# Casting the feed-forward weights to bf16 once, ahead of the layers, in an eight-core transformer kernel

## The diff under test

A new step list `em_wcast` runs once, after the loadback and before layer 0. It copies w1 and w2 of both layers, in pieces of 128 x 256, through SBUF into bf16 tensors in device memory: GpSimd loads, ScalarE copies to bf16, GpSimd stores. F then loads bf16 weights from those tensors straight into its weight tiles, all issued by SyncE; the staging buffers and VectorE's casts in F are gone, and the bias loads move from GpSimd to SyncE.

```diff
+        self.w1bf = [nc.dram_tensor(f"w1bf{l}", [D, 2 * HID], BF16, kind="Internal").ap() for l in range(2)]
+        self.w2bf = [nc.dram_tensor(f"w2bf{l}", [HID, D], BF16, kind="Internal").ap() for l in range(2)]
...
                         d(eng.dma_start(
-                            out=wstf[:, 0:cw],
-                            in_=G[f"w1_{l}"][dc * 128:(dc + 1) * 128,
+                            out=w1a[dc][:, ci * 128:ci * 128 + cw],
+                            in_=self.w1bf[l][dc * 128:(dc + 1) * 128,
                                              c0:c0 + cw]))
...
-                    S.step("sync" if dc % 2 == 0 else "gpsimd", emlw,
-                           reads=[f"wstf_r{wp}"],
-                           writes=[f"wstf{wp}"], n_dma=2,
+                    S.step("sync", emlw, reads=[("w1bf", l)],
+                           writes=[("w1", dc, ci)], n_dma=2,
...
-                    S.step("vector", emcw, reads=[f"wstf{wp}"],
-                           writes=[("w1", dc, ci), f"wstf_r{wp}"],
...
-                self.dma("gpsimd", wstf[0:cw, 0:1024],
-                         G[f"w2_{l}"][c0:c0 + cw, 0:1024],
-                         [f"wstf_r{wp}"], [f"wstf{wp}"],
+                self.dma("sync", w2q[ci][0:cw, :],
+                         self.w2bf[l][c0:c0 + cw, 0:1024],
+                         [("w2bf", l)], [("w2q", ci)],
...
+    def em_wcast(self):
+        wcf = [sb(f"wcf{i}", [128, 256], F32) for i in range(2)]
+        wcb = [sb(f"wcb{i}", [128, 256], BF16) for i in range(2)]
+        def chunk(src, dst, r0, rw, o, ww, okey, tag):
+            wp = par[0]
+            par[0] ^= 1
+            self.dma("gpsimd", wcf[wp][0:rw, 0:ww], src[r0:r0 + rw, o:o + ww],
+                     [], [("wcf", wp)], tag=f"wci{tag}")
+            def emc(eng, d, wp=wp, rw=rw, ww=ww):
+                return eng.copy(out=wcb[wp][0:rw, 0:ww], in_=wcf[wp][0:rw, 0:ww])
+            S.step("scalar", emc, reads=[("wcf", wp)], writes=[("wcb", wp)], tag=f"wcc{tag}")
+            self.dma("gpsimd", dst[r0:r0 + rw, o:o + ww], wcb[wp][0:rw, 0:ww],
+                     [("wcb", wp)], [okey], tag=f"wco{tag}")
+        for l in range(2):
+            for r in range(8):
+                for o in range(0, 2 * HID, 256):
+                    ww = min(256, 2 * HID - o)
+                    chunk(G[f"w1_{l}"], self.w1bf[l], r * 128, 128, o, ww, ("w1bf", l), ...)
+            for r0 in range(0, HID, 128):
+                rw = min(128, HID - r0)
+                for o in range(0, 1024, 256):
+                    chunk(G[f"w2_{l}"], self.w2bf[l], r0, rw, o, 256, ("w2bf", l), ...)
...
     B.em_loadback()
     B.S.barrier()
+    B.em_wcast()
```

More of the change, by code:

```diff
@@ L282, in _declare_dram @@
         self.hbspill = nc.dram_tensor("hbs", [D, HB], BF16, kind="Internal").ap()
+        self.w1bf = [nc.dram_tensor(f"w1bf{l}", [D, 2 * HID], BF16,
+                                    kind="Internal").ap() for l in range(2)]
+        self.w2bf = [nc.dram_tensor(f"w2bf{l}", [HID, D], BF16,
+                                    kind="Internal").ap() for l in range(2)]
         self.y = nc.dram_tensor("y", [D, TOK], F32, kind="ExternalOutput").ap()
@@ L1760, in em_ffn @@
         bg = [sbq(f"F{l}_bg{i}", [128, 1], F32) for i in range(6)]
-        wstf2 = [sbq(f"F{l}_wst{i}", [128, 1024], F32) for i in range(2)]
         gl2 = [sbq(f"F{l}_gl{i}", [128, 512], BF16) for i in range(2)]
-        wpar = [0]
         pendF = [None]
@@ L1770, in em_ffn, with emlw @@
                 for dc in range(8):
-                    wp = wpar[0]; wpar[0] ^= 1
-                    wstf = wstf2[wp]
-                    def emlw(eng, d, dc=dc, c0=c0, cw=cw, wstf=wstf):
+                    def emlw(eng, d, dc=dc, c0=c0, cw=cw, ci=ci):
                         d(eng.dma_start(
-                            out=wstf[:, 0:cw],
-                            in_=G[f"w1_{l}"][dc * 128:(dc + 1) * 128,
+                            out=w1a[dc][:, ci * 128:ci * 128 + cw],
+                            in_=self.w1bf[l][dc * 128:(dc + 1) * 128,
                                              c0:c0 + cw]))
                         d(eng.dma_start(
-                            out=wstf[:, 512:512 + cw],
-                            in_=G[f"w1_{l}"][dc * 128:(dc + 1) * 128,
+                            out=w1g[dc][:, ci * 128:ci * 128 + cw],
+                            in_=self.w1bf[l][dc * 128:(dc + 1) * 128,
                                              HID + c0:HID + c0 + cw]))
                         return None
-                    S.step("sync" if dc % 2 == 0 else "gpsimd", emlw,
-                           reads=[f"wstf_r{wp}"],
-                           writes=[f"wstf{wp}"], n_dma=2,
+                    S.step("sync", emlw, reads=[("w1bf", l)],
+                           writes=[("w1", dc, ci)], n_dma=2,
                            tag=f"F{l}.w1l{qi}.{ci}.{dc}")
[L1789 to L1795, removed]
-                    S.step("vector", emcw, reads=[f"wstf{wp}"],
-                           writes=[("w1", dc, ci), f"wstf_r{wp}"],
-                           tag=f"F{l}.w1c{qi}.{ci}.{dc}")
             for ci, (c0, cw) in enumerate(quarter):
-                wp = wpar[0]; wpar[0] ^= 1
-                wstf = wstf2[wp]
                 def emld(eng, d, ci=ci, c0=c0, cw=cw):
@@ L1808, in emld @@
                     return None
-                S.step("gpsimd", emld, reads=[("b1r", ci)],
+                S.step("sync", emld, reads=[("b1r", ci)],
                        writes=[("b1", ci)], n_dma=2, tag=f"F{l}.bl{qi}.{ci}")
-                self.dma("gpsimd", wstf[0:cw, 0:1024],
-                         G[f"w2_{l}"][c0:c0 + cw, 0:1024],
-                         [f"wstf_r{wp}"], [f"wstf{wp}"],
+                self.dma("sync", w2q[ci][0:cw, :],
+                         self.w2bf[l][c0:c0 + cw, 0:1024],
+                         [("w2bf", l)], [("w2q", ci)],
                          tag=f"F{l}.w2l{qi}.{ci}")
[L1816 to L1821, removed]
             for (tr0, tw) in ftiles:
@@ L1962, in em_loadback @@
                      [], [f"hb{c}"], tag=f"lbh{c}")
+    def em_wcast(self):
+        nc, es, S, G = self.nc, self.es, self.S, self.G
+        sb = lambda n, sh, dt: es.enter_context(nc.sbuf_tensor(n, sh, dt))
+        wcf = [sb(f"wcf{i}", [128, 256], F32) for i in range(2)]
+        wcb = [sb(f"wcb{i}", [128, 256], BF16) for i in range(2)]
+        par = [0]
+        def chunk(src, dst, r0, rw, o, ww, okey, tag):
+            wp = par[0]
+            par[0] ^= 1
+            self.dma("gpsimd", wcf[wp][0:rw, 0:ww],
+                     src[r0:r0 + rw, o:o + ww],
+                     [], [("wcf", wp)], tag=f"wci{tag}")
+            def emc(eng, d, wp=wp, rw=rw, ww=ww):
+                return eng.copy(out=wcb[wp][0:rw, 0:ww],
+                                in_=wcf[wp][0:rw, 0:ww])
+            S.step("scalar", emc, reads=[("wcf", wp)],
+                   writes=[("wcb", wp)], tag=f"wcc{tag}")
+            self.dma("gpsimd", dst[r0:r0 + rw, o:o + ww],
+                     wcb[wp][0:rw, 0:ww], [("wcb", wp)], [okey],
+                     tag=f"wco{tag}")
+        for l in range(2):
+            for r in range(8):
+                for o in range(0, 2 * HID, 256):
+                    ww = min(256, 2 * HID - o)
+                    chunk(G[f"w1_{l}"], self.w1bf[l], r * 128, 128, o, ww,
+                          ("w1bf", l), f"1.{l}.{r}.{o}")
+            for r0 in range(0, HID, 128):
+                rw = min(128, HID - r0)
+                for o in range(0, 1024, 256):
+                    chunk(G[f"w2_{l}"], self.w2bf[l], r0, rw, o, 256,
+                          ("w2bf", l), f"2.{l}.{r0}.{o}")
     def em_finale(self):
```

## The computation

```python
h = (h - mu) / jnp.sqrt(var + 1e-05) * lg + lb
h = h @ w1 + b1
a, g = jnp.split(h, 2, axis=-1)
h = a * jax.nn.gelu(g, approximate=False)
x = x + h @ w2 + b2
```

## The kernel as it stood

| | before |
|---|---|
| time, median of 2 runs | 9700.1 us (9654.41 to 9745.79) |
| time of the profiled execution | 9694.43 us |
| span of its slowest core | 9692.9 us |
| TensorE matmul busy | 5703.6 us (59%) |
| VectorE busy | 2287.8 us (24%) |
| ScalarE busy | 2401.1 us (25%) |
| GpSimd busy | 476.4 us (5%) |
| read from HBM, written | 215.74 MB, 27.26 MB |
| share of weight staging transfers (F_wst<-w) in the chain that ended last | 5% |

### Its profile

One profiled execution on the slowest core, in us unless ns is written; L12 is line 12 of the kernel. 1 busy time (PEld: TensorE's weight loads), 2 busy tenths in 40 slices (PEclk: granted clock), 3 DMA queues, 4 the chain that ended last, 5 costly groups with the idle time before them and its releaser, 6 DMA issues.

```text
span 9692.9 us, 61843 instructions; the slowest of 8 cores (9617.4 to 9692.9 us)
## 1 busy us (share of the span) xinstructions
PE 5703.6 (59%) x16902; PEld 1889.4 (19%) x16902; DVE 2287.8 (24%) x5001; ACT 2401.1 (25%) x3216; POOL 476.4 (5%) x898
## 2 busy tenths in 40 slices
PE   5545668585969969815356642665544466256552
PEld 2211112111212212101113311232211133022220
DVE  1402221222221111112232233222222222322223
ACT  1013335353535535402114420000011134100001
POOL 1110000000000000000000001001100000011110
PEclk9765555555555555555565555887775555577775
DMA  3211000001000000020000001001100000011112
GB/s 102 99 68 47 26 23 5 25 2 29 2 28 3 2 29 2 9 86 0 21 9 14 6 4 39 16 24 33 28 20 18 9 13 6 18 33 30 33 27 70
DMA packets 161280, 255.98 MB, mean 26 GB/s; under 512 B 37852, under 2 KB 100324, under 8 KB 159928
## 3 DMA queue, kind: packets, MB, share of 16 engines
q0 software_dynamic: 51008, 149.16, 5.2%
q1 hardware_dynamic: 109944, 102.86, 3.9%
HBM read 215.74 MB, written 27.26 MB: 25 GB/s over the span
## 4 chain that ended last, share of the span: by engine, by line
PE 51%; DMA 14%; DVE 14%; ACT 10%; issue 8%; POOL 2%; DVEq 1%; ACTq 0%; SPq 0%; POOLq 0%
PE psQK L825 9%; PE psAVb L897 5%; DMA F_wst<-w 5%; PE psAVa L897 4%; PE psQK L1833 4%; PE psQK L1848 4%; PE psQK L1267 3%; DMA A_xqs<-xq 3%; PE psQK L1895 3%; PE psQK L664 3%; DVE psQK L850 2%; ACT A_expb L870 2%; PE psAVb L1576 2%; PE psQK L728 1%; PE psAVb L1534 1%
## 5 line engine op out<-in xcount | busy, mean ns | idle before, releaser
L825 PE MATMUL psQK<-A_qh,A_K 64*128 64x512 bf16 x2240 | 1091.7, 621 | 264.1 <-DVE rb_scr L1125 210.0
L870 ACT ACTIVATE A_expb<-psQK,okbandc 128x1536 bf16<-128x1536 f32 (+2 forms) x592 | 837.3, 1415 | 874.2 <-PE psQK L825 456.0
L1833 PE MATMUL psQK<-F_h,F_w1a 128*128 128x512 bf16 (+2 forms) x1760 | 446.3, 403 | 788.5 <-DVE F_h L1874 545.7
L897 PE MATMUL psAVa<-A_expb,A_V 128*65 128x512 bf16 x1120 | 555.8, 630 | 131.3 <-ACT A_expb L870 82.1
L897 PE MATMUL psAVb<-A_expb,A_V 128*65 128x512 bf16 x1120 | 554.2, 628 | 112.7 <-ACT A_expb L870 110.8
L1864 ACT ACTIVATE F_gl<-psQK,F_bg 128x512 bf16<-128x512 f32 (+2 forms) x220 | 146.6, 667 | 1860.1 <-PE psQK L1848 1235.6
L1267 PE MATMUL psQK<-B_ct,B_wqk 128*128 128x512 bf16 (+2 forms) x768 | 314.5, 589 | 477.3 <-DVE B_ct L380 477.3
L850 DVE TENSOR_TENSOR psQK<-psQK,mtri1c 128x512 f32<-128x512 f32 x448 | 290.6, 694 | 1155.8 <-PE psQK L825 1155.8
L870 ACT ACTIVATE A_expb<-psQK,zcol 128x1536 bf16<-128x1536 f32 (+1 forms) x240 | 335.9, 1400 | 574.0 <-DVE psQK L850 244.2
L1848 PE MATMUL psQK<-F_h,F_w1g 128*128 128x512 bf16 (+2 forms) x1760 | 431.2, 392 | 0.0
L825 PEld LDWEIGHTS psQK<-A_qh,A_K 64*128 64x128 bf16 x2240 | 202.0, 119 | 1124.7 <-issue 1124.4
(11 more groups left out here) (238 smaller groups left out, 6052.7 us busy)
## 6 DMA issues: line engine op xcount, KB each, us to landing
A_xs<-xk POOLq DMA_DIRECT2D x128, 256.0 KB, 4.5
A_xqs<-xq POOLq DMA_DIRECT2D x98, 256.0 KB, 3.0
F_wst<-w POOLq DMA_DIRECT2D x336, 64.0 KB, 2.3
F_wst<-w SPq DMA_DIRECT2D x336, 64.0 KB, 2.0
F_wst<-w POOLq DMA_DIRECT2D x42, 512.0 KB, 4.2
A_xs<-xq POOLq DMA_DIRECT2D x56, 256.0 KB, 4.1
xpos<-rb_scr POOLq DMA_DIRECT2D x32, 256.0 KB, 2.9
x_own<-xpos SPq DMA_DIRECT2D x16, 512.0 KB, 5.7
```

The costliest lines, as they stand in the source:

```text
L825: ii = eng.matmul(self.psQK[:, (base + i) * 512: (base + i + 1) * 512], Kt[hp][64 * side:64 * side + 64, kt * 128:(kt + 1) * 128], qh[hp][ ...
L870: ii = eng.activation(out=expb[par][:, a * 512:bnd * 512], in_=self.psQK[:, (base + a) * 512: (base + bnd) * 512], func=AF.Exp, scale=0.12 ...
L897: ii = eng.matmul(ps[0:65, :], Vt[:, kt * 1040 + (2 * hp + side) * 65: kt * 1040 + (2 * hp + side) * 65 + 65], expb[par][:, i * 512: (i + ...
L1833: ii = eng.matmul(self.bank(bka)[0:cw, 0:tw], w1a[dc][:, ci * 128:ci * 128 + cw], hbuf[dc][:, hofs:hofs + tw], start=(dc == 0), stop=(dc = ...
```

## Measured

Change in run time: +15.6%.

| | before | after |
|---|---|---|
| time, median | 9740.47 us (9653.21 to 9827.3, 10 runs) | 11231.45 us (11162.11 to 11300.01, 11 runs) |
| ratio to before | | 1.1556, 95% interval 1.1508 to 1.1603 |
| span of the profiled execution, slowest core | 9692.9 us | 11239.4 us |
| read from HBM, written | 215.74 MB, 27.26 MB | 249.28 MB, 60.81 MB |

The kernel became 15.6% slower; the forecast was 10810 us with 11200 us as its upper end. In some executions the cores of one half of the chip show a lower granted clock and take longer, and the ratio leaves these out, so it is not exactly the quotient of the two medians.

What follows compares the result with a forecast made beforehand. The prediction took a serial chain of 528 chunks, issued by GpSimd, as the added cost: 9700 us before, plus 1870 net for the chain, minus 760 saved in the feed-forward stage, gives 10810 us, between 10450 and 11200.

Steps and rivals of the forecast that it cites:

- What the feed-forward part gives back: At changes of quarter in the feed-forward stage: about 95 us saved in each of 8 quarters, 760 us.
- What covers part of the chain: Before ScalarE's first projection epilogue: only the stretch from 4248.08 to 4325.9 us hides conversion work, 78 us.
- the length of one link: In the conversion: store issue, load, copy and handoff sum to 3.7 us (3.2 to 4.3), times 528 is 1950 us.
- The load: In one conversion link: 2.42 us from the load's issue to the engine that reads it.
- The handoff to GpSimd: In one conversion link: handing back to GpSimd takes about 0.35 us.
- The copy itself: In one conversion link: copying 256 columns takes 0.38 us, from 0.586 for 512.
- The rival: In the conversion: chunks pipeline, load against store, at about 1.5 us each, giving 9650 us; chance of within 2% 0.03.
- Who is held: Ahead of layer 0: ScalarE's queue holds all copies before its first projection epilogue; a later barrier also waits for GpSimd.

## Looking back

### Why the direction was right and the size was not

**The main cause.** The change puts a serial chain of 528 small conversions ahead of layer 0, with TensorE idle. In the changed kernel it runs for 2343 us, and TensorE's longest wait in B0, the projections that come first in the layer, is 2261.4 us. Adding it alone to the kernel before cost 2241 us. It is latency and order, not bytes: with the next load issued ahead of the store, the same bytes took 2.59 us a piece in place of 4.44, and the kernel 10221.12 in place of 11231.45 us; with half as many pieces of twice the width it took 10202.34 us. The Trainium skill, page "DMA: Bandwidth & Descriptors", section "Anatomy of one DMA — SWDGE (gpsimd) path", says that a semaphore wait happens on the issuing sequencer before dispatch; the trace agrees, GpSimd sits 3.32 us in front of a store with the next load not yet issued. The Trainium skill, the same page, section "Rules for kernel authors", advises to issue a transfer early and to wait on it late; the run with the next load issued ahead of the store agrees, at 10221.12 us.

**What the feed-forward part gives back** was forecast as 95 us for each of 8 quarters (a quarter is a fourth of a layer's hidden columns, whose weights are loaded together), 760 us. It is 714 us between the two profiles. The mechanism was right: the stretch at the change of quarter that the forecast was read from fell from 118.17 to 17.45 us, 100.7 us. Over all 8 quarters the stretches from the last product before the load to the third chunk gave back 743 us (862.9 us before, 119.7 after), 93 each: about 102 where a quarter has six chunks and 84 where it has five, so it was partly luck that one of six, with a pause guessed too long, came near the mean. The flow of products between them took 26 us more (1399.4 us before, 1425.3 after; the granted clock in layer 1 was 0.79 to 0.91 before and 0.77 to 0.84 after). That is no effect that a run shows of the change: with the conversion alone added, the same feed-forward code as before took 1360.4 us for the same products.

**What covers part of the chain**, the first B0 loads, during which ScalarE is not wanted, was put at 78 us. The chain took 2343 us and moved ScalarE's first B0 epilogue by 2261: 82 us. Right.

**The step that failed is the length of one link** (issue of the store, load, copy, handoff back to GpSimd), put at 3.7 us, with 3.2 to 4.3 as its bounds. It measured 4.44. The shortfall, 0.74 x 528 = 391 us, is nearly the whole distance of 421 us between 10810 and 11231; the 46 us too much in the feed-forward term are the next part (between the profiles the kernel became 1546.5 us longer, where 1110 were forecast, and the two parts make up this distance of 436.5 within 1 us). Two of the link's four parts were off:

1. The load. 2.42 us, read from a transfer of 64 KB, stood for one of 128 KB. Measured 2.84 us from issue to the copy. The page before already held the sizes on either side, 64 KB at 2.3 and 256 KB at 3.0 us to landing, so 128 KB could have been put between them. In the changed kernel (KB each, median us to landing):

```profile
wcf<-w POOLq DMA_DIRECT2D x504, 128.0 KB, 2.6
...
wcf<-w POOLq DMA_DIRECT2D x24, 42.0 KB, 2.1
```

and with pieces of 512 columns:

```profile
rb_scr<-w POOLq DMA_DIRECT2D x122, 256.0 KB, 3.1
```

2. The handoff to GpSimd. 0.35 us was read as the gap between VectorE's last cast and GpSimd's next issue in the old weight load. It is 0.61 us after ScalarE's copy, and 0.61 us after VectorE's when VectorE did the copies. The old row was misread: two loads alternated, SyncE's and GpSimd's, and the casts of both came back to back, so the gap was counted from the wrong pair. The kernel before, timeline of VectorE in that load, and GpSimd's semaphore waits in front of its issue (how many, ns each, start of the first and the last):

```profile
6304.57 0.22 DVE L1793 CAST F_w1g<-F_wst 128x128 bf16<-128x128 f32 x1
...
6304.84 0.22 DVE L1793 CAST F_w1g<-F_wst 128x128 bf16<-128x128 f32 x1
6305.18 0.33 SPq L1775 DMA_DIRECT2D F_wst<-w  x1
```

```profile
L224 POOLq EVENT_SEMAPHORE  x2: 17/17/17, 6304.8 to 6304.9; - x2
```

GpSimd's issue followed at 6305.40. From the end of the second pair (6305.06) that is 0.34 us; from the end of the first (6304.79) it is 0.61. GpSimd's waits were through at 6304.90, while the second pair still ran, so it was the first pair that released GpSimd; the second released SyncE, whose issue started 0.12 us behind it. Where only one group of casts comes before the issue, nothing can be mixed up, and the kernel before had such a place, in phase A:

```profile
198.70 2.77 DVE L640 CAST A_xbr<-A_xs 128x512 bf16<-128x512 f32 x8 [21.52 <-PE psQK L664]
...
202.09 1.06 POOL L630 DMA_DIRECT2D A_xs<-xk  x2 [20.06 <-DVE A_xbr L640]
```

198.70 + 2.77 = 201.47, and 202.09 is 0.62 later. The copy itself, put at 0.38, took 0.40 us. With both parts right the link is 0.54 + 2.84 + 0.40 + 0.61 = 4.39 us, and the sum 9700 + 528 x 4.39 - 78 - 760 = 11180 us. The remaining 0.05 us of the mean are links longer than the one shown. The bounds of 3.2 to 4.3 us did not hold 4.44, because both errors went the same way and each had come from a single row.

**The rival**, pieces that pipeline at 1.5 us, did not come about. Even with the load ahead of the store a piece takes 2.59 us: there each store waits for the landing of the one before, since all stores of one weight name one resource. Whether it would fall further with a resource for each piece was not tried.

**Who is held.** The forecast had ScalarE's queue hold B0 back. In the changed kernel TensorE waited 2261.4 us for ScalarE's first epilogue; with the copies on VectorE it waited 2448.5 us for VectorE's B0 tiles instead (187.4 us of this it waits in the kernel before too), and the kernel took 11210.74 us. The queue that holds the copies is the gate.

### What to carry to other kernels

Work that is done once in place of repeatedly still has to be priced by how it is issued: count the links of its chain, write down every issue, landing, copy and handoff of one link at its own size, and multiply. A link that is multiplied by 528 deserves two independent rows for each part, since 0.1 us is 53 us here. And look at which engine queues the new steps stand in front of: an otherwise idle engine that does a conversion in order holds back all that it does later, while the loads that were made cheaper saved some 700 us, nearly all of it pauses at the changes of quarter.

### What the runs showed of the hardware

- From the end of a copy to the start of GpSimd's transfer issue that waits for it: 0.61 us, after ScalarE and after VectorE alike. GpSimd's semaphore waits are through after 0.11 us of it; 0.5 us pass between them and the issue. With the load ahead of the store, where the landing of a transfer released GpSimd, the issue started 0.54 us after that landing. SyncE's issue started 0.12 us after the casts that it waited for in the kernel before.
- A load issued by GpSimd in this kernel lands 2.1 us after its issue with 42 KB, 2.6 with 128 KB and 3.1 with 256 KB. The Trainium skill, page "DMA: Bandwidth & Descriptors", section "Anatomy of one DMA — SWDGE (gpsimd) path", gives about 2.0 us fixed plus bytes over 436 KB per us, which would be, as an estimate, 2.1, 2.3 and 2.6 us: at 42 KB the trace agrees, but here the part that grows with size is about twice as large (0.5 us from 128 to 256 KB, where the page's figures give 0.3). All 8 cores were loading; whether that is the reason no run shows.
- Doubling the bytes of a link lengthened it by 0.75 us of 4.39, so some 80% of it, taken as linear in size, did not depend on size.
